# Graph attention with a residual layer norm: statistics in two pieces, another order of the last head's ends, and a wait of ScalarE moved

### What does this kernel compute?

```python
h = einsum('ni,hif->hnf', x, W)              # N=6144, 512 -> 8 heads x 64
s1 = einsum('hnf,hf->hn', h, a1)
s2 = einsum('hnf,hf->hn', h, a2)
scores = leaky_relu(s1[:, :, None] + s2[:, None, :], 0.2)
scores = where(adj[None] > 0, scores, -9e15)
att = softmax(scores, axis=-1)
out = einsum('hnm,hmf->hnf', att, h)         # heads side by side: N x 512
y = x + elu(out)
return (y - mean(y)) / sqrt(var(y) + 1e-5)   # over the last axis
```

### What does the change do?

The statistics of the last block's rows are made in two pieces: the columns of seven heads (0 to 447) right after the seventh head was added, the last 64 columns at the end; the aggregation joins the two. In the last head, VectorE evacuates, weighs and divides the second half before it adds the first half's ELU, and makes the second half's statistics before the first half's shifts; ScalarE evacuates the second half before it makes the first half's exponential. ScalarE's wait for V's stores moves from the head of the main loop to its first evacuation. (Left out of the diff: the path for inputs that the fast one refuses, which indexes the same tile.)

```diff
--- before.py
+++ after.py
@@ -169,7 +169,7 @@
         ones = sb("ones", [P, P], F32)
         at_row = sb("at_row", [P, 32], F32)
         zero16 = sb("zero16", [P, P], F16)
-        stats = sb("stats", [P, IBT, 6], F32)
+        stats = sb("stats", [P, IBT, 2, 6], F32)
         mvs = sb("mvs", [P, IBT, 2], F32)
         std = sb("std", [P, IBT], F32)
         rstd = sb("rstd", [P, IBT], F32)
@@ -605,6 +605,10 @@
 
             def low_parts(n, half):
                 if half == 0:
+                    if n == 0:
+                        act.wait_ge(lo_made, 2 * NT)
+                        for e in range(2):
+                            act.wait_ge(v_stored[e], NT // 4 * 16)
                     act.wait_ge(half_summed, n + 1)
                     if n:
                         act.wait_ge(added, n)
@@ -640,9 +644,6 @@
                 act.activation(lx[i % 2], lx[i % 2], ACT.Identity, bias=lshift[:, i % 2:i % 2 + 1],
                                scale=lscale[:, i % 2:i % 2 + 1]).then_inc(ln_normed, 1)
 
-            act.wait_ge(lo_made, 2 * NT)
-            for e in range(2):
-                act.wait_ge(v_stored[e], NT // 4 * 16)
             for n in range(NHEADS):
                 b, h = n // NH, n % NH
                 for s in range(NSEG):
@@ -665,8 +666,8 @@
                     if s == 1 and n:
                         low_parts(n - 1, 0)
             low_parts(NHEADS - 1, 0)
+            low_parts(NHEADS - 1, 1)
             negative_part(NHEADS - 1, 0, HALVES[0])
-            low_parts(NHEADS - 1, 1)
             negative_part(NHEADS - 1, 1, HALVES[1])
             for k in range(2):
                 root(HALVES[k])
@@ -911,13 +912,19 @@
                     dve.wait_ge(ln_shift, i)
                 dve.bn_aggr(lmv[:, :], lstats[:, :]).then_inc(ln_aggr, 1)
 
+            def first_statistics():
+
+                dve.wait_ge(y_added, NH - 1)
+                for t in range(IBT):
+                    dve.bn_stats(stats[:, t, 0], y[:, t, 0:K - D]).then_inc(y_bn, 1)
+
             def statistics(tiles, part):
                 dve.wait_ge(y_added, NH + part)
                 for t in tiles:
-                    dve.bn_stats(stats[:, t], y[:, t, :]).then_inc(y_bn, 1)
+                    dve.bn_stats(stats[:, t, 1], y[:, t, K - D:K]).then_inc(y_bn, 1)
                 for t in tiles:
-                    dve.wait_ge(y_bn, t + 1)
-                    dve.bn_aggr(mvs[:, t], stats[:, t]).then_inc(y_aggr, 1)
+                    dve.wait_ge(y_bn, IBT + t + 1)
+                    dve.bn_aggr(mvs[:, t], stats[:, t].rearrange("p s f -> p (s f)")).then_inc(y_aggr, 1)
 
             def judge_early():
                 dve.wait_ge(ok_made, NHEADS - 1)
@@ -959,6 +966,7 @@
                                 add_elu(n - 1)
                         if s == NSEG - 1 and n == NHEADS - 1:
                             judge_early()
+                            first_statistics()
                     if n * NSEG + s in LN_TAKE:
                         take_rows(LN_TAKE[n * NSEG + s])
             n = NHEADS - 1
@@ -986,14 +994,14 @@
             join(n, 0)
             weigh(n, 0, cut[0], cut[1])
             divide(n, 0, cut[0], cut[1])
-            add_elu(n, 0, cut[0], cut[1])
             join(n, 1)
             weigh(n, 1, cut[1], cut[2])
             divide(n, 1, cut[1], cut[2])
+            add_elu(n, 0, cut[0], cut[1])
             statistics(range(cut[0], cut[1]), 0)
             add_elu(n, 1, cut[1], cut[2])
+            statistics(range(cut[1], cut[2]), 1)
             shifts(0)
-            statistics(range(cut[1], cut[2]), 1)
             judge()
             shifts(1)
 
...
```

More of the change, by code:

```diff
@@ L1052, in path @@
                     dve.wait_ge(g_norm, t * 6 + 2)
-                    dve.bn_stats(stats[:, 0], g_y).then_inc(g_norm, 1)
+                    dve.bn_stats(stats[:, 0, 0], g_y).then_inc(g_norm, 1)
                     dve.wait_ge(g_norm, t * 6 + 3)
                     dve.sem_inc(passed_dve, 1)
-                    dve.bn_aggr(mvs[:, 0], stats[:, 0]).then_inc(g_norm, 1)
+                    dve.bn_aggr(mvs[:, 0], stats[:, 0, 0]).then_inc(g_norm, 1)
                     dve.wait_ge(g_elu, t * 3 + 3)
```

### Where does the old version spend its time?

How to read it: one execution, slowest core, us unless ns; L and a number is a source line. 1 busy time by engine, 2 the same in 40 slices (tenths; PEclk the granted TensorE clock), 3 DMA queues, 4 the chain that set the end, 5 groups by cost and what they waited for, 6 DMA issues and landing times.

```text
span 2410.2 us, 83632 instructions
## 1 busy us (share of the span) xinstructions
PE 2356.2 (98%) x37640; PEld 2214.3 (92%) x37640; DVE 2225.2 (92%) x2086; ACT 2209.5 (92%) x2600; POOL 692.7 (29%) x688
## 2 busy tenths in 40 slices
PE   7999989999999999999999999999999999999996
PEld 3444589999999999999999999999999999999996
DVE  6477899999999999999999999999999999999996
ACT  3287799999999999999999999999999999999995
POOL 0000000000024352442533524425335244453550
PEclk9999999999999999999999999999999999999998
DMA  9699996776977768978678977788888889424221
GB/s 280 181 253 290 277 259 177 218 205 191 316 208 214 233 193 246 322 204 246 199 221 249 278 242 219 207 234 269 269 219 205 238 218 268 173 77 156 86 82 41
DMA packets 460488, 521.86 MB, mean 217 GB/s; under 512 B 208976, under 2 KB 381008, under 8 KB 441680
## 3 DMA queue, kind: packets, MB, share of 16 engines
q1 hardware_dynamic: 455680, 514.92, 73.9%
q10 hardware_dynamic: 4448, 1.57, 0.3%
HBM read 398.20 MB, written 80.48 MB: 199 GB/s over the span
## 4 chain that ended last, share of the span: by engine, by line
PE 82%; ACT 5%; DMA 3%; DVE 2%; SPq 1%; issue 1%; ACTq 0%; DVEq 0%
PE ps L1148 82%; ACT shared L540 4%; DMA v_scratch<-shared 1%; DMA v_scratch<-adjt 1%; SPq L374 1%; DMA v_scratch<-z 1%; DMA adjt<-adj_f 0%; DVE shared L823 0%; DVE shared L798 0%; ACT adjt L585 0%; DVE adjt L798 0%; SPq L359 0%; ACT shared L585 0%; DVE z L798 0%; DVE shared L809 0%
## 5 line engine op out<-in xcount | busy, mean ns | idle before, releaser
L1148 PE MATMUL ps<-shared 128*128 128x130 f16 x36864 | 2100.9, 220 | 10.7 <-DVE z L864 4.4
L1148 PEld LDWEIGHTS ps<-shared 128*128 128x128 fp8e4 x36864 | 2099.7, 97 | 12.5 <-DVE shared L823 7.8
L540 ACT ACTIVATE shared<-z,n 128x1024 int8<-128x1024 f32 x912 | 959.9, 1138 | 0.0
L540 ACT ACTIVATE shared<-s1b,n 128x1024 int8<-128x1024 f32 x899 | 946.6, 1139 | 8.6 <-DMA v_scratch<-shared 8.6
L823 DVE TENSOR_TENSOR shared<-shared,adjt 128x2048 int32<-128x2048 int32 x288 | 659.4, 2290 | 69.7 <-ACT shared L540 66.3
L831 DVE TENSOR_TENSOR shared<-shared,adjt 128x2048 int32<-128x2048 int32 x288 | 657.7, 2284 | 3.5 <-PE ps L1148 3.3
L1234 POOL TENSOR_SCALAR lt<-lmv 128x1 f32<-128x1 f32 x40 | 108.7, 2719 | 1490.8 <-DVE lmv L912 1490.8
L722 DVE TENSOR_SCALAR adj_f<-adj_in 128x2048 uint8<-128x2048 int32 x144 | 175.8, 1221 | 20.5 <-DMA adjt<-adj_f 20.3
L809 DVE TENSOR_SCALAR shared<-s1b,sc 128x1024 int8<-128x1024 f32 x253 | 180.7, 750 | 0.0
L1124 PE MATMUL ps<-shared 128*128 128x512 f32 x384 | 169.0, 600 | 4.7 <-ACT z L585 2.3
L809 DVE TENSOR_SCALAR shared<-z,sc 128x1024 int8<-128x1024 f32 x240 | 171.5, 749 | 0.0
(11 more groups left out here) (108 smaller groups left out, 766.3 us busy)
## 6 DMA issues: line engine op xcount, KB each, us to landing
shared<-v_scratch SPq DMA_DIRECT2D x144, 1040.0 KB, 7.7
adj_in<-in_adj_dram SPq DMA_DIRECT2D x144, 1024.0 KB, 8.0
adjt_scratch<-z SPq DMA_DIRECT2D x120, 256.0 KB, 7.3
adjt<-adjt_scratch SPq DMA_DIRECT2D x30, 1024.0 KB, 8.0
v_scratch<-z SPq DMA_DIRECT2D x12, 1040.0 KB, 7.5
z<-in_x_dram SPq DMA_DIRECT2D x48, 256.0 KB, 4.8
s1b<-negs_scratch SPq DMA_DIRECT2D x24, 512.0 KB, 6.5
z<-negs_scratch SPq DMA_DIRECT2D x24, 512.0 KB, 6.5
```

What stands on the lines that cost most here:

```text
L540: return act.activation(cmp_i8[(n * NSEG + s) % 4][:, c // 2, c % 2], s1b[n % 2], ACT.Sign, bias=n2[:, h, s * SEG + c:s * SEG + c + 1])
L1148: return pe.matmul(ps[:, r // PER_BANK, at:at + REG], m[:, c // 2, c % 2, t * P:(t + 1) * P], V[hp][:, s * SEG + c, sg], start=first, stop ...
```

### How long did it take before?

| | us |
|---|---|
| time, median of 3 (2411.19 to 2413.12) | 2411.84 |
| the profiled execution, its time | 2411.99 |
| its span | 2410.2 |
| TensorE busy | 2356.2 (98%) |
| VectorE busy | 2225.2 (92%) |
| ScalarE busy | 2209.5 (92%) |
| attention matmuls (L1148), busy | 2100.9 |
| idle of TensorE just before them, in all | 10.7 |
| comparisons of ScalarE from s1b (L540), idle before them | 8.6 |

### Did it help?

About level: a run takes 0.38% less time than it did.

The changed kernel takes 2401.39 us (median of 5 runs, 2400.34 to 2403.21), beside 2411.19 us (5 runs, 2409.84 to 2413.12) for the kernel before: a ratio of 0.9962, with a 95% interval of 0.9950 to 0.9975.

A forecast was written before the change was run, and what follows sets the result against it. The prediction took TensorE to bound the kernel, 2356.2 of 2410.2 us busy. From 2411.8 us it subtracted 6.5 for the start and 0.4 for the end, giving 2404.9 us, range 2402.8 to 2408.0.

The forecast's parts named there:

- 6.5 us for the start: First heads: the gain from moving ScalarE's wait, with TensorE's stops of 7.68 us falling to about 1.2 us.
- 0.4 us for the end: After the last head: gain of 0.4 us, as the first shifts come perhaps that much earlier and ScalarE's normalising follows.
- ScalarE begins 8.6 us earlier: Main loop's head: ScalarE's first comparisons begin at about 288.2 instead of 296.8 us, no longer held by V's last store.
- TensorE's three stops in the first heads: Waits of 3.23, 1.64 and 2.81 us: the first two should vanish, the third leave about 1.2 us, through VectorE's queue.
- The forecast's strongest way to a slower kernel: VectorE's casts wait for transposes, so the start gains nothing; first shifts come 2.47 us or more later: 2414.7 us; slower 0.02.
- A stop is worth its length: First heads: the gain of 6.5 us was counted from TensorE's waits, 7.68 us before and about 1.2 us left.
- the second evacuation moving up by 0.3 us: Kernel's end: ScalarE's second evacuation moves from 2391.50 to about 2391.2 us.
- The 0.6 us for the remaining statistics: Kernel's end: of 2.47 us of statistics, an estimated 0.6 remain once seven heads' share goes into VectorE's idle 7.3 us.

### Why was the prediction wrong?

The main cause of the outcome is the moved wait: ScalarE no longer stands some 8.6 us for V's last store before its first comparisons of the main loop. With that part alone the kernel took 2399.36 us beside 2410.17, a ratio of 0.9956 (0.9943 to 0.9969); with everything else changed and only the wait put back, 2408.30 us, 0.9992 (0.9983 to 1.0001). The prediction named this cause and forecast the direction, but its sum was too small: 6.5 us for the start and 0.4 us for the end, 2404.9 us with a range from 2402.8, where 2401.39 us was measured.

- *ScalarE begins 8.6 us earlier.* Right. Measured from V's last low half, its comparisons start 0.39 us behind it instead of 9.12.
- *TensorE's three stops in the first heads, 7.68 us together, shrink to about 1.2 us, the first two vanishing.* Too good. 0.30, 0.96 and 1.31 us stay, 2.57 in all; the third was sized right. The mask of the first waiting segment came in time, as forecast, but the cast behind it in VectorE's queue then stood 1.84 us for an adjacency transpose, and from there VectorE's queue ran full up to the mask that the second stop waits for. The forecast's strongest way to a slower kernel, casts that wait for transposes, is thus real, but at most the first two stops, 1.26 us of TensorE, can be put down to it, and not the whole gain.
- *A stop is worth its length.* This is the step that failed. The sum took the idle rows alone and put the clock at nothing. After the first stop, of 3.0 to 3.5 us, TensorE ran at a granted clock of 0.50, 1.2 GHz, in all three traced kernels with the old wait (before, with the wait put back, and with only the statistics in two pieces); the 256 matmuls behind it took 15.97, 16.27 and 16.32 us, where 14.62 would do at 2.4 GHz. In the last two of these kernels the clock fell again after the third stop, of 2.8 us, for another 1.4 and 1.5 us. Without the wait no stop of these heads exceeds 1.3 us, and the clock stays at 2.4 GHz. By the traces the start is worth 8.1 us in the mean of the kernels with and without the old wait (4.9 of stops, about 2.5 of clock, the rest mostly gaps of unknown cause), not 6.5. That the two profiles of before and after by themselves give 6.4 us for the first heads (5.1 of stops and 1.3 of clock) is luck: there the stops that stayed and the clock that was left out nearly cancel.
- *The end gains 0.4 us, the second evacuation moving up by 0.3 us.* The term was mis-sized: 0.85 us, from TensorE's end to ScalarE's last normalising (13.25 us before, 12.40 in the changed kernel). ScalarE's second evacuation starts with TensorE's end, 0.04 us after it, and not 0.67 us after it as the forecast had it; in the new order nothing stands between the two evacuations. The 0.6 us for the remaining statistics were measured to the digit (0.60), and the second half's statistics do stand ahead of the first shifts.
- *The end, taken apart.* The statistics in two pieces alone, in the old order, shorten the end by as much (12.38 us): there the 1.28 us of the table load for the square root, between the exponential and the first shifts, takes back half of what the shorter statistics save. The Trainium skill, "ScalarE: Activation LUTs", What ACT_TABLE_LOAD costs, gives 1283 ns for the load, and 2.66 us for a switch with its drain. The trace agrees on the first (1.28 us), but the square root starts at 2395.06, 0.02 us after the load's end, so the measured switch is 1.3 us and that decides.
- *The range.* Start and end by the traces make 8.1 + 0.85 = 8.9 us, well inside the measured 6.0 to 12.1 us. Of the 10.6 us between the two profiles' spans 2.9 lie ahead of all that was changed, in code that reaches V's last low half at 283.6 to 287.7 us over five traces. The end's gain shows in the traces only: the kernel with the wait moved alone, without it, took 2399.36 us, 2.0 us less than the changed kernel, in another series of runs, and why is open. The times spread more with the old wait (8.3 us over 17 runs of the kernel before, 5.6 over 12 with the wait put back) than without it (2.9 and 1.8 us over five each). Why some executions of the same start are later was not tried, and whether the moved wait has a part in it stays open.

### What carries over to other kernels?

Put a wait where its reason is: this one kept a buffer from being overwritten some 35 us later (285.13 to 319.72 us), and at the loop's head it held an engine that had other work. Price a stop of TensorE with what follows it: look at the granted clock in short windows behind each stop of a few microseconds, since the slow matmuls count as busy. When several small changes shorten one chain, find the parallel chain that ends next (for the shorter statistics alone it was a table load), as their gains may not add.

### What was not expected of the hardware?

The clock's fall after a stop of nearly the same length is not the same each time: after 2.81 us the granted clock stayed at 1.00 in the kernel before and fell to 0.50 in the one with only the statistics in two pieces, and after 2.80 us it fell in the one with the wait put back. Stops of 0.30 to 1.64 us never lowered it in these heads. So kernels with the same stops can differ by 1.4 to 1.5 us here, without any difference in their idle time. Each kernel was traced once; whether two executions of one program differ in this way was not seen.
